# Storing a layer norm's scale and shift as rows turned by VectorE, in place of single numbers

## What was changed

GpSimd still computes scale and shift into `next_norm`, now 128 x 32 with the last 24 columns zero. VectorE turns this tile in blocks of 32 by 32 into `next_rows`: partition 32k + c then holds, for column c (4 of scale, 4 of shift), the 32 tokens 32k to 32k + 31 of a block. Four stores, one for each k, write eight runs of 32 numbers (128 bytes) each, in place of one store of 1024 single numbers. The row in memory has the same layout, and the load is the same. The turn stands on VectorE behind the first finish step; in tile 1 the statistics move ahead of two other steps.

```diff
+    BLOCK = 32
-        next_norm = sb("next_norm", [P, 2, NB])
+        next_norm = sb("next_norm", [P, BLOCK])
+        next_rows = sb("next_rows", [P, BLOCK])
...
-        st_norm = tally("st_norm", 1, 16, ahead=-2)
+        st_norm = tally("st_norm", P // BLOCK, 16, ahead=-2)
+        dve_rows = tally("dve_rows", 1, 1, ahead=-2)
...
             def spread_norm(t):
 
-                sp.wait_ge(pool_rstd.sem, pool_rstd.at(t - 1, 1))
+                sp.wait_ge(dve_rows.sem, dve_rows.at(t))
                 stand_alone(sp, spare, t)
-                st_norm.add(sp.dma_start(norm_rows.rearrange("a (k b p) -> p (a k) b", k=2, p=P), next_norm[:], allow_slow_non_contiguous=True))
+                for k in range(P // BLOCK):
+                    st_norm.add(sp.dma_start(norm_rows.rearrange("a (j k q) -> (a j) k q", j=2 * NB, q=BLOCK)[:, k, :],
+                                             next_rows[k * BLOCK:k * BLOCK + 2 * NB, :]))
                 sp.wait_ge(st_norm.sem, st_norm.at(t))
...
+            def next_to_rows(t):
+
+                dve.wait_ge(pool_rstd.sem, pool_rstd.at(t, 1))
+                dve_rows.add(dve.transpose(next_rows[:], next_norm[:]))
...
             lo_plain(T1, dve_loG12, 7)
+            next_statistics(1)
             set_flag(3)
             lo_plain(B22, dve_loG22, 8)
             finish(0, 1, 0)
+            next_to_rows(1)
             rest_x2(WHOLE, 1)
-            next_statistics(1)
...
                 next_statistics(t)
                 loG21(i)
                 finish(i, 1, 1)
+                next_to_rows(t)
                 rest_x2(WHOLE, t)
...
-                deviation(WHOLE, t, dve_var.sem, dve_var.at(t, 2), pool_rstd.add, (next_var, next_mean), (next_norm[:, 0, :], next_norm[:, 1, :]))
+                deviation(WHOLE, t, dve_var.sem, dve_var.at(t, 2), pool_rstd.add, (next_var, next_mean), (next_norm[:, 0:NB], next_norm[:, NB:2 * NB]))
...
+            pool.memset(next_norm[:], 0.0)
```

## The computation

```python
def _layernorm(x, axis=-1, eps=1e-05):
    m = jnp.mean(x, axis=axis, keepdims=True)
    v = jnp.var(x, axis=axis, keepdims=True)
    return (x - m) / jnp.sqrt(v + eps)

# mixing block, on x = layernorm(x)
x_prev = jnp.pad(x[:, :-1, :], ((0, 0), (1, 0), (0, 0)))
xk = x * time_mix_k + x_prev * (1.0 - time_mix_k)      # xv, xr alike
k = jnp.einsum('btd,ed->bte', xk, W_k)                 # v alike; r with a sigmoid
wkv = _wkv_scan(k, v, time_decay, time_first)          # recurrence over t
attn = jnp.einsum('btd,ed->bte', r * wkv, W_o)

# feed-forward block; _tlin(x, w, s) = (x @ w.T) * s
h = jax.nn.silu(_tlin(x, w1_w, w1_s)) * _tlin(x, w2_w, w2_s)
h = jax.nn.gelu(_tlin(h, h1_w, h1_s), approximate=False)
h = jax.nn.gelu(_tlin(h, h2_w, h2_s), approximate=False)
ffn = _tlin(h, w3_w, w3_s)

x = x + attn(layernorm(x)); x = x + ffn(layernorm(x))
```

## The kernel as it stood

| | |
|---|---|
| time, median of 3 runs | 1563.61 us (1560.7 to 1564.35) |
| the profiled execution's own time | 1560.13 us |
| its span | 1558.4 us |
| TensorE busy, share of the span | 1489.7 us, 96% |
| VectorE busy | 1135.4 us, 73% |
| ScalarE busy | 998.8 us, 64% |
| mean granted clock of TensorE, of full speed | 0.979 |
| DMA packets, of these under 512 bytes | 119038, 24160 |
| VectorE idle until the load of `norm` lands | 82.3 us in 14 waits |
| issue of one store of `norm_rows` on SyncE's queue, median | 0.383 us |
| its time from issue to landing, min / median / max | 9.5 / 10.7 / 12.0 us |
| VectorE idle, at the wait for `norm` in the tile shown below | 6.04 us |

### Profiler output for the unedited kernel

The page is one execution under the profiler, slowest core; times in us unless marked ns, Lnnn a source line. Parts: engine busy times, 40 slices in busy tenths (PEclk is TensorE's granted clock), DMA queues, the critical chain, the costliest instruction groups (busy, mean ns, idle before and its releaser), DMA issues.

```text
span 1558.4 us, 27977 instructions
## 1 busy us (share of the span) xinstructions
PE 1489.7 (96%) x10236; PEld 1330.0 (85%) x10236; DVE 1135.4 (73%) x1585; ACT 998.8 (64%) x1525; POOL 99.6 (6%) x127
## 2 busy tenths in 40 slices
PE   8997999999999999998999989999999998989998
PEld 7987897988979789797897978979798897978998
DVE  6784877768787686876858778587776877768655
ACT  7884664757647576575765747567476664757655
POOL 1111000010100101001010010100001010010100
PEclk9999999999999999999999999999999999999999
DMA  9978474765737568375673756747566473755653
GB/s 352 385 284 212 163 254 84 241 149 177 244 101 249 117 202 224 114 254 109 208 207 135 244 118 203 202 146 242 110 219 171 164 253 86 248 137 188 197 171 134
DMA packets 119038, 300.02 MB, mean 193 GB/s; under 512 B 24160, under 2 KB 55520, under 8 KB 117216
## 3 DMA queue, kind: packets, MB, share of 16 engines
q1 hardware_dynamic: 110848, 291.75, 55.7%
q0 software_dynamic: 8160, 7.87, 7.5%
HBM read 265.44 MB, written 33.09 MB: 192 GB/s over the span
## 4 chain that ended last, share of the span: by engine, by line
PE 72%; DMA 14%; DVE 6%; issue 3%; ACT 3%; POOL 1%; DVEq 0%; SPq 0%; POOLq 0%; ACTq 0%
PE acc L710 24%; PE acc L708 24%; PE att L601 10%; DMA norm_rows<-next_norm 10%; DMA norm<-norm_rows 4%; PE att L640 3%; PE acc L682 3%; DVE blocks L1692 2%; PE acc L683 2%; PE acc L837 2%; PE acc L839 2%; ACT blocks L1146 1%; DVE stats L1474 1%; ACT op_hi L1106 1%; POOL next_norm L2097 1%
## 5 line engine op out<-in xcount | busy, mean ns | idle before, releaser
L708 PE MATMUL acc<-op_hi,ring 128*128 128x256 f32 x3360 | 811.5, 286 | 0.5 <-issue 0.5
L710 PE MATMUL acc<-op_lo,ring 128*128 128x256 f32 x3360 | 789.4, 279 | 0.0
L708 PEld LDWEIGHTS acc<-op_hi,ring 128*128 128x128 f32 x3360 | 632.3, 188 | 19.0 <-issue 17.6
L710 PEld LDWEIGHTS acc<-op_lo,ring 128*128 128x128 f32 x3360 | 633.6, 189 | 11.3 <-issue 10.0
L1706 DVE TENSOR_TENSOR op_lo<-blocks,op_hi 128x1024 fp32r<-128x1024 f32 (+2 forms) x271 | 339.7, 1269 | 79.5 <-ACT op_hi L1106 72.7
L1106 ACT ACTIVATE op_hi<-blocks 128x1024 fp32r<-128x1024 f32 (+2 forms) x263 | 284.5, 1093 | 141.3 <-DVE blocks L1701 83.9
L682 PE MATMUL acc<-x_hi,w_rnd 128*128 128x512 f32 x420 | 183.0, 436 | 58.5 <-DVE blocks L1692 58.5
L683 PE MATMUL acc<-x_lo,w_rnd 128*128 128x512 f32 x420 | 179.5, 427 | 0.0
L682 PEld LDWEIGHTS acc<-x_hi,w_rnd 128*128 128x128 f32 x420 | 85.6, 204 | 92.3 <-DVE blocks L1692 73.1
L1102 ACT ACTIVATE fresh<-acc,vec 128x512 f32<-128x512 f32 x105 | 71.3, 683 | 122.7 <-DVE blocks L1692 70.8
L1146 ACT ACTIVATE blocks<-acc,vec 128x256 f32<-128x256 f32 x268 | 104.9, 476 | 68.1 <-PE acc L710 60.8
(11 more groups left out here) (214 smaller groups left out, 1900.7 us busy)
## 6 DMA issues: line engine op xcount, KB each, us to landing
ring<-scratch SPq DMA_DIRECT2D x426, 512.0 KB, 4.2
scratch<-stage SPq DMA_DIRECT2D x11, 1024.0 KB, 12.2
stage<-in_w_ffn SPq DMA_DIRECT2D x10, 1024.0 KB, 10.6
x_in<-in_x SPq DMA_DIRECT2D x32, 256.0 KB, 4.6
out<-x_next SPq DMA_DIRECT2D x30, 256.0 KB, 4.6
out<-mix_v POOLq DMA_DIRECT2D x30, 256.0 KB, 8.9
mix_r<-in_x_T SPq DMA_DIRECT2D x14, 512.0 KB, 10.0
norm<-norm_rows SPq DMA_DIRECT2D x14, 512.0 KB, 3.8
```

Of the source, the lines that this page charges most:

```text
L708: pe.matmul(out, act(w), act(op_hi[:, k, c, :]), start=(begins and c == 0 and m % 2 == 0), stop=False, skip_group_check=True)
L710: mm = pe.matmul(out, act(w), act(op_lo[:, k, c, :]), start=False, stop=(c == QC - 1), skip_group_check=True)
```

## Timing with the edit

Change in run time: -5.8%.

| | before | after |
|---|---|---|
| time, median | 1563.63 us (1560.7 to 1564.35) | 1472.53 us (1469.84 to 1473.66) |
| span of the profiled execution | 1558.4 us | 1468.1 us |
| TensorE busy, share of the span | 1489.7 us, 96% | 1459.3 us, 99% |
| mean granted clock of TensorE | 0.979 | 1.000 |
| DMA packets under 512 bytes | 24160 | 10496 |

The kernel became faster by 91.1 us: the ratio is 0.9418, with a 95% interval of 0.9401 to 0.9436.

The account below looks back on a forecast made before the run. The prediction took TensorE, 96% busy, to set the end. Per tile 4.2 us of stall plus 1.7 us of clock, 82 us over 14 tiles, counted at 90% as 74 us off 1563.6, gave 1489 us, range 1478 to 1515.

Parts of the forecast that it names:

- The main cause: VectorE's wait for the norm, 82.3 us over 14 tiles, holds back products and stalls TensorE 58.5 us in 28 waits.
- The arrival: In the tile shown, the norm lands at 814.5 us, 6.6 us earlier; VectorE waits 5.9 us per tile.
- the clock's term: TensorE's lower granted clock after the stall, 0.50 and 0.65 in two 2 us stretches, costs 1.7 us per tile.
- the tenth taken off: Only 90% of 82 us counted, 74 us, since loading x transposed or VectorE's extra work may leave a remnant.
- The strongest rival: Four small stores in a row land no sooner; turn and issues add 1.5 us per tile, about 1585 us; slower: chance 0.03.

## Review

### Why the prediction had the cause right and the gain too small

**The main cause.** VectorE waited in each of 14 tiles for the norm's scale and shift to come back from memory, 82.3 us in all; its products, which free TensorE's banks, stood behind that wait, so TensorE ran dry for 58.5 us and then ran for a time at a lower clock. The change brings the norm before it is needed: VectorE's wait is 0.9 us, TensorE's 0.3 us. With the slow store of single numbers kept, but the norm's load left out and nobody waiting for it, the kernel took 1472.55 us, the same as the changed kernel's 1472.53 us. So that wait is the whole of the 91.1 us.

**The arrival was forecast in time, from terms that were off both ways.** The prediction had the norm arrive 9.1 us after GpSimd's end; it was 8.1 us in the tile shown of the changed kernel (758.3 to 766.4). The store was bounded by the landing of a load 128 times its size and took less: 2.8 us from the first of four issues until the next transfer was issued, not 4.9. The load took 4.6 us there in place of 3.7. That the two errors partly cancelled is luck; the margin came out at 1.6 us where 0.7 was forecast. The turn, 0.20 us, stood where VectorE was otherwise idle. The Trainium skill, "DMA: Bandwidth & Descriptors", section "Rules for kernel authors", says that a transfer whose last dimension isn't contiguous becomes one descriptor per element and should be rearranged. The trace agrees: packets under 512 bytes fell by 13664, or 976 per tile, close to the 992 by which 1024 single numbers exceed 32 runs.

**The step that failed first: the clock's term.** The prediction took 1.7 us per tile for the lost clock, from the one tile that it looked at, or 24 us in all. TensorE's busy time, for the same matmuls, fell by 30.4 us, 2.2 us per tile. In the tile looked at, eight matmuls started 0.43 us apart behind the stall (1.2 GHz), where later ones started 0.235 us apart (2.4 GHz): 8 x 0.195 = 1.6 us, near the 1.7. But something is lost around each wait at full clock too (behind the second wait of that tile the first matmul took 0.33 us until the next one started), so that this tile and its like, nine in all, lost about 2.0 us, and four of the other five, where the low clock lasted longer, 2.7 to 3.0 us. The mean clock stood on the profile before, and it gives an estimate without any choice of tile, (1 - 0.979) x 1558.4 = 32.7 us, which is nearer. The Trainium skill, "TensorE: Matmul & The Clock Gate", section "HAM oscillation — how this bites in real kernels", counts half of the throttled time as the penalty. The rows agree where TensorE has work: a stretch of 2 us at 0.50 has five matmuls where one at full clock has ten. Where it waits, they show no such penalty: in one tile 1.88 us of the low clock fell into a wait that was counted as stall already.

**The step that failed second: the tenth taken off.** The prediction counted 90% of its sum, 74 of 82 us, since the load of x transposed or VectorE's extra work might leave a remnant. Almost nothing was left: TensorE's wait for these products was 0.3 us. The worry about the load had a ground: in the kernel before it landed up to 13.5 us after its issue, and without the wait for the norm VectorE comes to it about 11.9 us after. But it was small: with the single numbers kept and nobody waiting for the norm, that load was as slow as before (10.3 us in the median) and VectorE waited for it for 0.9 us in all. In the changed kernel it landed within 7.4 us. With the stall at 58.5 us, the busy time's 30.4 us and nothing taken off, the forecast would have been 1563.6 - 88.9 = 1474.7 us, against the 1472.5 us measured.

**What the sum held without being named.** The change also moves one tile's statistics ahead. That alone, with the old store, took 1557.46 us beside 1562.88 us: 5.4 us of the 91, through the longest stall (8.1 us), which the 58.5 us already contained.

**The strongest rival, four small stores no sooner than one of many numbers,** did not come: 2.8 us against 11.7 us. How near it would have been to harm shows in the changed kernel with its new stores made three times over, so that the norm came 6.8 us later: 1544.35 us. The new margin is small: with the stores made twice, 3.0 us later, the kernel took 1490.82 us, as the norm comes only 1.0 to 2.0 us before VectorE wants it.

Whether the longer runs or the split into four transfers makes the store fast was not tried apart.

### What to carry to other kernels

A tiny transfer of single elements can be the costliest link of a chain: look at what an in-order engine has queued behind the wait for it, and price the change by the stall of the engine that sets the end, not by the transfer. If that engine stalls, add what the clock loses, estimated from the mean clock of the whole span or from all tiles, and not from one. In place of a flat discount, ask of each transfer that could be waited for next when it lands and when it will be wanted: a wait that stood hidden behind the one removed has no row of its own before. Afterwards measure how much margin is left.

### What the runs showed of the hardware that was not expected

The store of 1024 single numbers (4 KB) slowed its neighbours: a 512 KB load, issued 2.2 us ahead of it, took 10.0 us to land in the median, and 5.7 us beside the store of runs; a 256 KB accumulating store took 8.9 and 4.2 us. The slower pace of the kernel is not the reason: with the store of runs made three times, at 1544.35 us, the two took 5.9 and 4.3 us. The load's median hides two groups: beside the single numbers it landed in 5.1 to 6.1 us in five of the 14 tiles and in 11.3 to 13.5 us in seven, and why a tile falls into one or the other stays open. None of this cost time here: with the single numbers kept and the norm not waited for, the kernel was as fast as the changed one.

A short stall could lower the clock: of 14 tiles in the kernel with doubled stores, the three with a stall of 1.8 us or more did (0.93 over 24 us), those with one of up to 1.2 us did not. In the kernel with tripled stores, stalls of 0.9 to 1.2 us with a second of 2.3 to 2.4 us lowered it in eight tiles and left it at 1.00 in four.
